# Local attention in 192 units: softmax weights normalised before their transposes, value products with stationary values

## What was changed

The score step takes the two groups of four heads in one go, with the matmuls of rows 0 to 63 and of rows 64 to 127 taking turns, each group into its own PSUM bank. ScalarE takes the exponential straight from the score bank, with the negated maximum as a bias and with the sum of each head as a second output, one instruction for each head of 128 columns, eight a unit in place of two. VectorE inverts the sums and multiplies the weights by them on their way to SBUF (step P), before the transposes. The value products hold 64 columns of values stationary and move 128 columns of transposed weights; the heads of a pair write to partitions 0 to 63 and 64 to 127. Their result is already transposed, so step O leaves TensorE, and the normalisation of the outputs leaves VectorE. The factor 8 moves into the query's rotary table. The three orders are new. The diff, cut to its core:

```diff
...
@@ -52,10 +52,10 @@
 
 
 
-PERIOD = ["N0", "S0", "O", "S1", "M0", "Q", "B0", "T0", "K", "B1", "V0", "T1", "W0", "R0", "C", "V1", "W1"]
-
-DVE_PERIOD = ["N0", "S0", "O", "S1", "Q", "M0", "X", "V0", "K", "R0", "V1", "N2", "W1"]
-ACT_PERIOD = ["O", "S0", "Q", "S1", "B0", "T0", "M0", "K", "T1", "B1", "C", "N1"]
+PERIOD = ["N0", "S0", "Q", "K", "T0", "M0", "B0", "B1", "C", "T1", "R0", "W0", "W1", "V0"]
+
+DVE_PERIOD = ["N0", "S0", "S1", "O", "P0", "Q", "P1", "M0", "X", "K", "R0", "N2", "W1"]
+ACT_PERIOD = ["O", "S0", "S1", "Q", "T0", "K", "M0", "B0", "B1", "T1", "C", "N1"]
 UNITS = 2 * BATCH
 
 
...
@@ -373,7 +373,7 @@
 
         def in_period(u, order=PERIOD):
 
-            here = {"S": 0 <= u < UNITS, "T": 0 <= u < UNITS, "V": 0 <= u < UNITS, "Q": u + 2 < UNITS,
+            here = {"S": 0 <= u < UNITS, "T": 0 <= u < UNITS, "P": 0 <= u < UNITS, "V": 0 <= u < UNITS, "Q": u + 2 < UNITS,
                     "K": u + 2 < UNITS, "B": 0 <= u + 1 < UNITS, "C": 0 <= u + 1 < UNITS, "O": u >= 1,
                     "W": u >= 4 and u % 4 == 0, "X": u % 2 == 1 and u + 3 < UNITS,
                     "M": u == UNITS - 1, "R": u == UNITS - 1, "N": u == UNITS}
...
@@ -606,16 +606,18 @@
                 for kind, e in in_period(u):
                     if kind == "S":
                         pe.wait_ge(b_copied, primed(g * 2 + 2))
-                        pe.wait_ge(s_sub, primed(g * 2))
-                        b = bank[2 + e]
-                        pe.matmul(b[:, :], ident_bf[:, :], band_bf[:, None, :].to_broadcast([P, GROUP, SEQ]),
-                                  start=True, stop=True)
-                        r = slice(DH * e, DH * e + DH)
+                        pe.wait_ge(p_norm, primed(g * 2))
+                        for half_ in range(2):
+                            pe.matmul(bank[2 + half_][:, :], ident_bf[:, :], band_bf[:, None, :].to_broadcast([P, GROUP, SEQ]),
+                                      start=True, stop=True)
                         for i in range(GROUP):
                             cols = slice(i * P, (i + 1) * P)
-                            ins = pe.matmul(b[:, cols], qkT[r, 0, cols], qkT[r, 1, cols], start=False, stop=True,
-                                            skip_group_check=True)
-                        ins.then_inc(s_mm, 1)
+                            for half_ in range(2):
+                                r = slice(DH * half_, DH * half_ + DH)
+                                ins = pe.matmul(bank[2 + half_][:, cols], qkT[r, 0, cols], qkT[r, 1, cols], start=False, stop=True,
+                                                skip_group_check=True)
+                                if i == GROUP - 1:
+                                    ins.then_inc(s_mm, 1)
                     elif kind in "QK":
                         n = "QK".index(kind)
                         if u == -2:
@@ -641,30 +643,21 @@
                         for j in range(4):
                             ins = pe.transpose(bank[4][:, j * P:(j + 1) * P], qkr[:, e, j * P:(j + 1) * P], ident[:, :])
                         ins.then_inc(b_mm, 1)
-                    elif kind == "O":
-
-                        pe.wait_ge(o_norm, primed(g * 2))
-                        pe.wait_ge(t_copied, primed(g * 2))
-                        for i in range(4):
-                            h = HPC * (1 - odd) + 2 * i
-                            ins = pe.transpose(bank[5][:, i * P:(i + 1) * P], outs[:, h:h + 2, :], ident[:, :])
-                        ins.then_inc(o_mm, 1)
                     elif kind == "T":
-                        pe.wait_ge(s_exp, primed(g * 2 + e + 1))
-                        if e == 0:
-                            pe.wait_ge(o_lo, primed(g))
-                        else:
-                            pe.wait_ge(t_copied, primed(g * 2 + 1))
+                        pe.wait_ge(p_norm, primed(g * 2 + e + 1))
+                        pe.wait_ge(t_copied, primed(g * 2 + e))
                         for i in range(GROUP):
                             ins = pe.transpose(bank[5][:, i * P:(i + 1) * P], probs[:, e, i * P:(i + 1) * P], ident[:, :])
                         ins.then_inc(t_mm, 1)
                     elif kind == "V":
-                        pe.wait_ge(t_copied, primed(g * 2 + e + 1))
+                        pe.wait_ge(t_copied, primed(g * 2 + 2))
                         pe.wait_ge(v_copied, primed(g + 1))
-                        pe.wait_ge(o_norm, primed(g * 2 + e))
+                        pe.wait_ge(o_lo, primed(g))
                         for i in range(GROUP):
-                            ins = pe.matmul(bank[6][:, i * VA:(i + 1) * VA], probsT[:, e, i * P:(i + 1) * P],
-                                            vals[:, HPC * odd + 2 * i + e, :], start=True, stop=True)
+                            cols = slice(i * P, (i + 1) * P)
+                            for half_ in range(2):
+                                ins = pe.matmul(bank[6][DH * half_:DH * half_ + DH, cols], vals[:, HPC * odd + 2 * i + half_, :],
+                                                probsT[:, half_, cols], start=True, stop=True)
                         ins.then_inc(v_mm, 1)
                     elif kind == "W":
                         gp = layer * (BATCH // 2) + (pair - 1 if u < UNITS else pair)
...
@@ -825,8 +818,12 @@
             def period(u, g, layer, pair):
                 for kind, e in in_period(u, ACT_PERIOD):
                     if kind == "S":
-                        act.wait_ge(s_sub, primed(g * 2 + e + 1))
-                        nc.scalar.activation(probs[:, e, :], probs[:, e, :], ACT.Exp, scale=8.0).then_inc(s_exp, 1)
+                        act.wait_ge(s_max, primed(g * 2 + e + 1))
+                        for i in range(GROUP):
+                            cols = slice(i * P, (i + 1) * P)
+                            ins = nc.scalar.activation(bank[2 + e][:, cols], bank[2 + e][:, cols], ACT.Exp, bias=smax[:, e, i:i + 1],
+                                                       accum_out=esum[:, e, i:i + 1])
+                        ins.then_inc(s_exp, 1)
                     elif kind in "QK":
                         n = "QK".index(kind)
                         if u == -2:
@@ -839,9 +836,9 @@
                         nxt = g + 1 if u >= 0 else g
                         act.wait_ge(val_mm, primed(nxt + 1))
                         if u > -1:
-                            act.wait_ge(v_mm, primed(nxt * 2 - 2))
+                            act.wait_ge(v_mm, primed(nxt - 1))
                         h = HPC * ((u + 1) % 2)
-                        nc.scalar.copy(vals[:, h:h + HPC, 0:DH],
+                        nc.scalar.copy(vals[:, h:h + HPC, :],
                                        bank[3 * u % 2][:, :].rearrange("p (h d) -> p h d", h=HPC)).then_inc(v_copied, 1)
                     elif kind == "B":
                         nxt = g + 1 if u >= 0 else g
@@ -849,15 +846,15 @@
                         act.wait_ge(s_mm, primed(nxt * 2))
                         nc.scalar.copy(qkT[:, e, :], bank[4][:, :]).then_inc(b_copied, 1)
                     elif kind == "O":
-                        act.wait_ge(o_mm, primed(g))
+                        act.wait_ge(v_mm, primed(g))
                         if u % 4 == 1:
                             act.wait_ge(w_mm, primed((layer * (BATCH // 2) + pair) * 2))
                         k, half_ = (u - 1) % 2, (u - 1) // 2 % 2
                         nc.scalar.copy(oT[:, 0, 4 * k:4 * k + 4, half_ * SEQ:(half_ + 1) * SEQ],
-                                       bank[5][:, :].rearrange("p (c t) -> p c t", c=4)).then_inc(o_hi, 1)
+                                       bank[6][:, :].rearrange("p (c t) -> p c t", c=4)).then_inc(o_hi, 1)
                     elif kind == "T":
                         act.wait_ge(t_mm, primed(g * 2 + e + 1))
-                        act.wait_ge(v_mm, primed(g * 2))
+                        act.wait_ge(v_mm, primed(g))
                         nc.scalar.copy(probsT[:, e, :], bank[5][:, :]).then_inc(t_copied, 1)
 
                     elif kind in "MN":
...
@@ -1056,10 +1051,12 @@
 
                 dve.wait_ge(qk_in, (layer + 1) * 32)
                 for a in range(2):
-                    nc.vector.tensor_tensor(rope_q[:, a, 0, :], rope_t[:, 2 * a, :], qk_scale[:, a, :], ALU.mult)
+                    nc.vector.scalar_tensor_tensor(out=rope_q[:, a, 0, :], in0=rope_t[:, 2 * a, :], scalar=QK_SCALE[a],
+                                                   in1=qk_scale[:, a, :], op0=ALU.mult, op1=ALU.mult)
                     for lo, hi in ((0, HALF), (HALF, 0)):
-                        ins = nc.vector.tensor_tensor(rope_q[:, a, 1, lo:lo + HALF], rope_t[:, 2 * a + 1, lo:lo + HALF],
-                                                      qk_scale[:, a, hi:hi + HALF], ALU.mult)
+                        ins = nc.vector.scalar_tensor_tensor(out=rope_q[:, a, 1, lo:lo + HALF], in0=rope_t[:, 2 * a + 1, lo:lo + HALF],
```

(55 more changed lines are left out.)

## The computation

```
x = x + tanh(g_xattn) * cross_attention(layernorm(x), ctx)
y = layernorm(x)
for i in range(6):
    q, k, v = split(shift_tokens(y) @ Wqkv[i])            # 16 heads of 64
    q, k = rotary(l2norm(q) * qs), rotary(l2norm(k) * ks)
    sim = q @ k.T * 8.0                                   # 128 x 128 a head, causal band of 64
    attn = softmax(where(mask, -max_float, sim))
    y = (attn @ v) @ Wo[i] + y
    y = gated_ffn(layernorm(shift_tokens(y))) + y
out = x + tanh(g_ffn) * y
```

## The kernel as it stood

| what | value |
|---|---|
| time, median of 3 (lowest, highest) | 3628.51 us (3625.45, 3632.04) |
| span of the profiled execution (one run by itself, beside the three timed ones) | 3621.4 us |
| TensorE matmul busy | 3462.4 us (96%) |
| VectorE busy | 2565.4 us (71%) |
| ScalarE busy | 1545.6 us (43%) |
| GpSimd busy | 1561.7 us (43%) |
| chain that ended last, by engine | PE 75%, DVE 17%, issue 5%, ACT 2% |
| maximum of four heads (VectorE, line 1075) | 685 ns each, 384 of them |
| minus maximum (VectorE, line 1078) | 691 ns each, 384 of them |
| exponential of four heads (ScalarE, line 829) | 628 ns each, 384 of them |
| copy of transposed weights (ScalarE, line 861) | 591 ns each, 384 of them |
| square of a query or key chunk (ScalarE, line 837) | 597 ns each |

### One profiled run, no edit

One profiled execution on the slowest core, in us unless ns is written; L12 is line 12 of the kernel. 1 busy time (PEld: TensorE's weight loads), 2 busy tenths in 40 slices (PEclk: granted clock), 3 DMA queues, 4 the chain that ended last, 5 costly groups with the idle time before them and its releaser, 6 DMA issues.

```text
span 3621.4 us, 64786 instructions
## 1 busy us (share of the span) xinstructions
PE 3462.4 (96%) x21404; PEld 2926.8 (81%) x21404; DVE 2565.4 (71%) x5217; ACT 1545.6 (43%) x2756; POOL 1561.7 (43%) x1213
## 2 busy tenths in 40 slices
PE   6999899999999999999999999999999999999998
PEld 5888688887788887788887888887888877888876
DVE  3554887765887756878756877856877856877755
ACT  3433444444444434444444444434444434444443
POOL 0000666630666630666620766611666612666610
PEclk8887899999999999999999999999999999999998
DMA  2000100001000001000001000000000001000001
GB/s 66 30 24 28 37 1 0 0 14 35 24 0 0 0 14 42 17 0 0 0 21 36 17 0 0 0 25 32 17 0 0 0 25 32 16 0 0 0 31 64
DMA packets 63187, 58.74 MB, mean 16 GB/s; under 512 B 29892, under 2 KB 54592, under 8 KB 63040
## 3 DMA queue, kind: packets, MB, share of 16 engines
q1 hardware_dynamic: 63040, 56.88, 5.3%
HBM read 52.67 MB, written 4.19 MB: 16 GB/s over the span
## 4 chain that ended last, share of the span: by engine, by line
PE 75%; DVE 17%; issue 5%; ACT 2%; POOL 1%; DVEq 0%; DMA 0%; POOLq 0%; SPq 0%; ACTq 0%
PE bank L320 14%; PE bank L322 13%; PE bank L321 13%; PE bank L616 9%; PE bank L666 5%; DVE work L1044 4%; PE bank L650 3%; DVE work L1046 3%; DVE work L1049 3%; PE bank L659 3%; PE bank L642 3%; DVE work L1053 2%; PE bank L517 2%; PE bank L611 2%; PE bank L559 2%
## 5 line engine op out<-in xcount | busy, mean ns | idle before, releaser
L1232 POOL TENSOR_TENSOR work<-work 128x512 f32<-128x512 f32 x384 | 487.8, 1270 | 987.6 <-DVE work L1046 985.2
L1236 POOL TENSOR_TENSOR work<-work,half 128x8 f32<-128x8 f32 x384 | 644.1, 1677 | 29.2
L320 PE MATMUL bank<-wqkv,xs 128*128 128x512 f32 x1156 | 507.3, 439 | 16.5 <-DVE work L1046 11.5
L322 PE MATMUL bank<-wqkv,xs 128*128 128x512 f32 x1156 | 458.7, 397 | 0.0
L616 PEld LDWEIGHTS bank<-work 64*128 64x128 f32 x3072 | 370.1, 187 | 109.4 <-issue 109.4
L321 PE MATMUL bank<-wqkv,xs 128*128 128x512 f32 x1156 | 456.3, 395 | 0.0
L616 PE MATMUL bank<-work 64*128 64x128 f32 x3072 | 443.7, 285 | 0.0
L1240 POOL TENSOR_TENSOR work<-work 128x512 f32<-128x512 f32 x384 | 400.6, 1043 | 30.1
L666 PEld LDWEIGHTS bank<-work 128*128 128x128 f32 x3072 | 394.1, 194 | 23.5 <-issue 7.4
L666 PE MATMUL bank<-work 128*128 128x65 f32 x3072 | 393.4, 272 | 5.2 <-ACT work L861 5.2
L1044 DVE TENSOR_TENSOR work<-bank,rope_q 128x256 f32<-128x256 f32 x772 | 289.5, 416 | 130.5 <-ACT work L837 110.4
(11 more groups left out here) (135 smaller groups left out, 6974.5 us busy)
## 6 DMA issues: line engine op xcount, KB each, us to landing
work<-in_L_ffn_Wqkv_dram SPq DMA_DIRECT2D x42, 512.0 KB, 3.6
work<-in_L_ffn_W_dram SPq DMA_DIRECT2D x24, 341.0 KB, 3.2
work<-in_L_ffn_Wo_dram SPq DMA_DIRECT2D x14, 512.0 KB, 3.4
work<-in_x_dram SPq DMA_DIRECT2D x32, 128.0 KB, 2.1
work<-in_L_ffn_W_dram SPq DMA_DIRECT2D x6, 512.0 KB
work<-in_ctx_dram SPq DMA_DIRECT2D x16, 128.0 KB, 2.1
x_after_xattn<-work SPq DMA_DIRECT2D x16, 128.0 KB, 1.9
work<-x_after_xattn SPq DMA_DIRECT2D x8, 256.0 KB, 2.8
```

What stands on the lines that cost most here:

```text
L320: pe.matmul(out_ap, lhs(0), rhs(0), start=first, stop=False)
L322: return pe.matmul(out_ap, lhs(1), rhs(0), start=False, stop=last)
L1232: nc.gpsimd.tensor_tensor(qkr[:, n, :], m1[:, n, :], m2[:, n, :], ALU.add).then_inc(rope_sum, 1)
L1236: nc.gpsimd.tensor_tensor(rnorm[:, n, :], norm2[:, n, :], half[:, 0:HPC], ALU.pow).then_inc(rnorms, 1)
```

## Forecast, written ahead of the run

The prediction took TensorE to bound the kernel before, and one long chain after: 13.2 us a unit against 12.3 to 12.5 us, 0.8 us more for 192 units, some 150 us, giving 3770 us, range 3520 to 3960.

## On the chip

Run time went up by 3.6%.

The changed kernel takes 3762.16 us (median of four runs, 3751.32 to 3764.71), the kernel before 3627.82 us on the same chip. The ratio is 1.0365, with a 95% interval of 1.0349 to 1.0381: slower by 134 us.

A forecast was written before the change was run, and what follows sets the result against it.

The forecast's parts named there:

- TensorE's saving: On TensorE: output transposes (0.58 us a unit) leave, scores and values cost about 1.1 us each; work falls some 2.2 us a unit.
- The fallback of the forecast: Scores and values on TensorE: if the array's halves do not overlap, they keep their old cost and time goes to 3950 us.
- The chain's length: From the end of one unit's scores through the next scores: 11.9 us without W, 13.2 us on average with W.
- The chain's path: Maximum, eight exponentials, query square, four rotary steps, second normalisation, its transposes, their copy, values, next scores: one serial chain.
- six matmuls: Projection chunks on TensorE: two a unit, of six matmuls at 0.23 us each, were to hide in the chain.
- The length before: Unit of the kernel before: taken as 12.3 to 12.5 us, making the change 0.8 us a unit slower, some 150 us.

## Looking back

### Why the prediction was right

The forecast was 3770 us and slower; the changed kernel took 3762 us against 3628 us. The direction and its reason held: TensorE got less work and more idle time, and a chain across the engines set the unit. That the number came within 8 us was in good part luck, since a unit of the kernel before was taken as too short, which made the loss too large, and the clock and the ends of the layers were left out, which made it too small.

Why it is slower. The main cause of the outcome is that the new order makes each unit (one sequence and eight heads, 192 in all) one serial chain through ScalarE, whose eight exponentials with sums (0.345 us apart, 2.76 us) come first. TensorE lost 262 us of work, but in the middle of a layer it fell from 98% to 83% busy, and a unit grew from 12.78 to 13.09 us on average. With the exponentials as two instructions of 512 columns, without bias and sums, a unit took 11.04 us in place of 11.84 us and the kernel 3588 us, 174 us less and below the kernel before. The shorter units alone are 145 of these 174 us (0.75 us each on average, over 192), so what the added instructions with bias and sums cost is more than the 134 us that the change lost. No run kept the new instructions in the old order, so what the new order costs by itself is not known.

TensorE's saving. The forecast was about 1.1 us each for the scores and values of eight heads, if matmuls of different halves of the array overlap. Measured: 1.14 and 1.09 us. With the same matmuls ordered half by half, the values took 1.58 us, a unit 0.49 us more and the kernel 3827 us. So the overlap is shown. The fallback of the forecast, 3950 us if the halves do not overlap, is not tested by that kernel, since there the second half still starts while the first runs. Nor does it come out of the forecast's own terms: twice 1.09 and twice 0.84 us in place of twice 1.1 us are 1.66 us more in each unit of the chain, 319 us, and so near 4090 us. TensorE's busy time fell by 262 us, where 2.2 us a unit had been forecast, 422 us. The low clock, at which a matmul of 512 columns takes 0.63 in place of 0.39 us, takes some of it back; how much was not worked out.

The chain's length. The forecast was 11.9 us for a unit without W (the output projection, once in four units), 5.1 us more with it, 13.2 us on average. Measured: 11.84, 5.01 and 13.09 us.

The chain's path was only half right. The forecast led it from the exponentials through the query's square, four rotary steps and the second normalisation to the last transposes. In the trace it goes on through ScalarE instead: square of the query, copy of transposed weights, square of the key, copy of transposed queries, then the transposes of keys and the value chunk, 1.4 us for six matmuls, which the forecast had hidden beside the chain. The two paths meet at the last transposes 0.24 us apart. With both normalisations moved ahead of the rotation a unit took 11.60 us and the kernel 3735 us; with the normalisation left out altogether it took the same 11.59 us. So the normalisation ahead of the transposes, taken by itself, costs 0.24 us a unit.

The length before. The step that was mis-sized is "against 12.3 to 12.5 us before": four units had taken 51.1 us, so 12.78 us each. The forecast's "0.8 us more for each of 192 units, some 150 us" was really 0.31 us and 60 us. This is where the luck lies: with the right length before, its own 13.2 us would have given some 80 us, and about 3710 us.

What the forecast left out. It had no term for the clock. In the changed kernel the granted clock fell to 0.5 (1.2 GHz, half of the full 2.4 GHz) for some 3 us at a time, 228 us in all behind 400 us against 101 us before, and a unit hit on its value chunk took 13.19 us. With four matmuls of 0.21 us, whose results nobody reads, added between the transposes of queries and keys, a drop touched 3 units in place of 21 and the kernel took 3727 us, 35 us less. Nor had it a term for the ends of the layers, where no chunks of later units are left to cover the chain: from the last unit of the second layer to the first of the third the trace has 150.0 us against 144.7 us. The two profiled executions, 141.5 us apart, divide like this. The 186 distances from one unit to the next within a layer add up to 2451 us against 2347 us. At their undisturbed lengths (144 of 11.84 us and 42 with W of 16.85 us) they would be 2413 us, so 66 us are longer units; the other 39 us are in units that the low clock touched and in the first ones of a layer, and with the four added matmuls 9 of them were left. The five passages from the last unit of a layer to the first of the next and the end behind the last unit took 32 us more, and the start 5 us more. So about half of the loss is the chain in steady units, and the rest is what the forecast had no term for.

### What to carry to other kernels

Work that leaves a busy engine is only worth what the next chain allows. Before moving a reduction into an instruction's bias and accumulator, count the instructions that this splits it into, and see on which in-order queue they stand and who waits behind them: four short ones cost more than twice one long one here. When two paths of nearly equal length meet, shortening one gains only the difference. And idle time on TensorE has a second price, its clock, so read the granted clock beside every experiment that takes work away.

### What the hardware showed

A kernel got 116 us slower by leaving work out (3878 against 3762 us), with units that were 0.25 us shorter where the clock stayed up. The clock was low for 531 us in place of 228 us behind 400 us, and a drop touched 102 units in place of 21. TensorE's wait before the transposes of keys had grown from 1.3 to 1.9 us. Four added matmuls in each of those gaps brought the kernel to 3667 us, 211 us less, with the clock at 1.00 in the middle of a layer. With both normalisations merely moved ahead of the query rotation the units were as short, 11.6 us, but with 2.4 us of idle time in place of 2.6 us, and a drop touched only 25.

Value products whose stationary matrices fill different column halves of the array overlap like scores in different row halves: 16 records took 1.09 us taking turns and 1.58 us half by half, and the score records 1.16 against 1.71 us. Half by half does not end the overlap: the second half's first score matmul started 0.55 us after the first of all, 0.6 us before the first half was done.

Each exponential with a sum is followed by a read of the accumulator of 0.2 us, which overlaps the next exponential: the instructions start 0.345 us apart. What the read costs by itself was not measured.
